# Attention scores contracted over 32 rows per head, one-part maximum and shared accumulators in an 8-core transformer block

## The chip, the cores and the metric

The kernel runs on the 8 cores of one Trainium2 chip. Each core takes 4 of the 32 samples and runs the same program; nothing is exchanged between cores. The metric is the device time in microseconds (us) of the slowest core.

## What is computed

A gated cross-attention over 64 channels and 256 positions, then a gated feed-forward layer with 8 experts of which each row uses 2:

```python
x = x + tanh(g_xattn) * xattn(layernorm(x), ctx)   # x, ctx: (32, 64, 256)
x = x + tanh(g_ffn)   * moe(layernorm(x))
# xattn, 8 heads of 8 channels, rotary position on q and k:
scores = einsum('bhtc,bhsc->bhts', q, k) / sqrt(8)
out = einsum('bhts,bhsc->bhtc', softmax(scores), v);  return Wo @ out + bo
# moe: top 2 of 8 gate scores, softmax over the two,
y += w_e * (silu(x @ W1[e].T) * (x @ W2[e].T)) @ W3[e].T      # 176 hidden units
```

## The kernel before

Two samples of 64 channels fill the 128 partitions (a pair, `p`); a core has 2 pairs. A pair has 16 heads (8 of each sample), handled in groups of 4 heads: 4 groups per pair, 8 groups (`n`) in all. Queries and keys are rotated, then split in a rounded part `kq_hi` and a rest `kq_lo`, both fp32r.

Work of one group `n`:

- `stack_k`, `stack_q` (L295, L304, two matmuls each): selection matrices `sel_r` with all 128 rows spread the group's 4 heads over 4 blocks of 32 partitions in `stk_bank`. A block has 24 used rows (high, high, rest against high, rest, high).
- ScalarE copies: `copy_q` (L587) for `qS`; `mask_k` (L593), once per head, for the head's 24 rows of `kM[.., h, :]`, a tile whose other rows of the head's copy are zero and whose rows 24 to 31 of the own block are one. The zeros come from three memsets (L882, L1003), the ones from L643.
- `score(n, h)` (L316): two matmuls contracting over 128 partitions, `qS` against `kM[.., h, :]`, into `s_bank[h % 2]`. VectorE's `row_max` (L765) reduces the bank to the negated maximum `negm`.
- `split_max` (L776, L779): VectorE writes the maximum as a bf16 value and a bf16 rest into rows 24 and 25 of each block of `mpl`. `add_max` (L326): two bf16 matmuls with `ident_b` transpose `mpl` and add it onto the stacked queries in `stk_bank`; ScalarE copies the sum to `qM` (`copy_qm`, L604).
- `score_t(n, h)` (L338): two matmuls, `kM` against `qM`, give the transposed scores minus the maximum in `st_bank[h % 2]`; ScalarE takes the exponential (`expo`, L610).
- `weigh(n, s)` (L352), twice 4 matmuls of 32 output rows, one per head, into `pv_bank`; `vE` holds the values and a column of ones, so the denominator comes along.
- `normalise(n, k)` in four VectorE steps: transpose out of `pv_bank` (L786), reciprocal (L789), product (L792), transpose into `att` (L796). `pv_bank` is free for the next group when step 0 is done.

After a pair's four groups, `project_out(p)` (L361, 4 matmuls of 64 output rows), the residual, its statistics, `norm_x1`, `turn_x2` (L368), `split_x2`, and the expert layer (`up` L376, `turn_h` L413, `down` L423, and their ScalarE and VectorE steps) follow. TensorE starts on the expert layer of pair 0 while group 7 is finished. GpSimd meanwhile splits the expert weights into rounded part and rest (L990, L992, L997, L999), as their DMAs land.

All orders are written out by hand; each engine runs its list in order and waits on semaphores. For groups 3 to 6 TensorE runs, per pass of the loop:

```python
score(n, 1); weigh(n - 3, 1); score_t(n - 1, 0); score(n, 2)
stack_k(n + 1); stack_q(n + 1); score(n, 3); score_t(n - 1, 1)
weigh(n - 2, 0); score_t(n - 1, 2); score(n + 1, 0); score_t(n - 1, 3)
add_max(n)
```

and VectorE runs `row_max(n, 0)`, `normalise(n-4, 3)`, `row_max(n, 1)`, `normalise(n-3, 0)`, `row_max(n, 2)`, `row_max(n, 3)`, `normalise(n-3, 1)`, `split_max(n, 0)`, `normalise(n-3, 2)`, `split_max(n, 1)`. After the loop VectorE does `residual(0)` and its statistics, `normalise(4, 3)`, steps 0 and 1 of group 5, `norm_x1(0)`, the rest of group 5, `split_x2(0)`, group 6, the routing of pair 0, `glu_u(0)`, group 7, and then the rest of the expert layer.

Of the kernel before, what the change touches and what calls it, by code (L numbers as in the profile page):

```python
# [30 lines left out]
P = 128  # L31
# [3 lines left out]
GROUPS = PAIRS * GPP  # L35
Q = P // GH
# [20 lines left out]
C_ALL = C_IOTA + E  # L57
# [25 lines left out]
def constants():  # L83
    out = np.zeros((P, C_ALL), np.float32)

    rows = ((0, 1), (2,), (0, 2), (1,))
    sel = np.zeros((GPP, GH, KCH, 4, P), np.float32)
    for kind in range(4):
        for j in range(GH):
            for r in rows[kind]:  # L90
                for c in range(KCH):
                    sel[:, j, c, kind, Q * j + r * KCH + c] = 1.0
    out[:, C_SEL:C_SEL + 4 * P] = sel.reshape(P, 4 * P)
    out[:, C_ID:C_ID + P] = np.eye(P, dtype=np.float32)
    out[:, C_IOTA:C_IOTA + E] = np.arange(E, dtype=np.float32)
    return out


def build(nc, x, ctx_in, w_proj, table_a, table_c, gates, w_o, w_up, w_down, out):
# [3 lines left out]
    with ExitStack() as stack:  # L103
# [6 lines left out]
        def sem(name):  # L110
# [5 lines left out]
        wo = sb("wo", [P, 2, C + 1])  # L116
# [4 lines left out]
        ident, iota8 = cst[:, C_ID:C_ID + P], cst[:, C_IOTA:C_IOTA + E]  # L121
        gts = sb("gts", [P, 2])
        sel_r = sb("sel_r", [P, 4, GPP, P], F32R)
        ident_b, zeros_b = sb("ident_b", [P, P], BF16), sb("zeros_b", [P, 512], BF16)
# [14 lines left out]
        qS = sb("qS", [P, KBUF, T], F32R)  # L139
        kM = sb("kM", [P, KBUF, GH, T], F32R)  # L140
        qM = sb("qM", [P, 2, T], F32R)
        negm = sb("negm", [P, 2, GH, TC])
        mpl = sb("mpl", [P, 2, TC, P], BF16)
        probs = sb("probs", [P, 2, GH, TC, T])
        oT = sb("oT", [P, 2, T])
        rden = sb("rden", [P, 2, T // Q, 1])
        att = sb("att", [P, PAIRS, GPP, T])
# [107 lines left out]
        def _(pe):  # L255
# [26 lines left out]
            def stack_k(n):  # L282
                p, g = n // GPP, n % GPP
                if p == 0:
# [3 lines left out]
                if n < GPP:  # L288
                    pe.wait_ge(sel_ready, g + 1)
                if n == 1:  # L290
                    pe.wait_ge(k_masked, GH)
                if n >= 2:
                    pe.wait_ge(qm_copied, n - 1)
                for part, src in enumerate((kq_hi, kq_lo)):
                    mm = pe.matmul(k_stack(n), sel_r[:, 2 + part, g, :], src[:, p, 0, :],  # L295
                                   start=(part == 0), stop=(part == 1))
                mm.then_inc(k_stacked, 1)

            def stack_q(n):

                p, g = n // GPP, n % GPP
                for part, src in enumerate((kq_hi, kq_lo)):
                    pe.wait_ge(rope[p], 2 * ROPE if p else 2 * ROPE - 2 + part)
                    mm = pe.matmul(stk_bank[n % 2][:, 0:T], sel_r[:, part, g, :], src[:, p, 1, :],  # L304
                                   start=(part == 0), stop=(part == 1), skip_group_check=True)
                mm.then_inc(q_stacked, 1)
# [23 lines left out]
            def score_t(n, h):  # L330
# [4 lines left out]
                if 4 * n + h >= 2:  # L335
                    pe.wait_ge(exp_done, 4 * n + h - 1)
                for s in range(TC):
                    mm = pe.matmul(st_bank[h % 2][:, s * T:(s + 1) * T], kM[:, n % KBUF, h, s * P:(s + 1) * P],  # L338
                                   qM[:, n % 2, :], start=True, stop=True)
                mm.then_inc(scored_t, 1)  # L340

            def weigh(n, s):

                p, g = n // GPP, n % GPP
                if s == 0:
                    pe.wait_ge(exp_done, 4 * n + 4)
                    if n == 0:
                        pe.wait_ge(v_copied, PAIRS)
                    if n >= 1:
                        pe.wait_ge(norm_steps, 4 * n - 3)  # L350
                for j in range(GH):
                    mm = pe.matmul(pv_bank[Q * j:Q * j + Q, 0:T], vE[:, p, s, g * GH + j, :],  # L352
                                   probs[:, n % 2, j, s, :], start=(s == 0), stop=(s == TC - 1))
# [3 lines left out]
            def project_out(p):  # L357
                pe.wait_ge(norm_steps, 4 * GPP * (p + 1))
                for g in range(2):
                    for b in range(2):  # L360
                        mm = pe.matmul(aux[b * C:(b + 1) * C, 0:T], wo[:, g, 0:C], att[:, p, 2 * b + g, :],  # L361
                                       start=(g == 0), stop=(g == 1))
# [78 lines left out]
            for g in range(2):  # L441
                for b in range(2):
                    mm = pe.matmul(s_bank[1][b * C:(b + 1) * C, 0:1], wo[:, g, 0:C], wo[:, g, C:C + 1],
                                   start=(g == 0), stop=(g == 1))
# [118 lines left out]
        def _(act):  # L563
            def copy_sel(g):
                rows = slice(g * GH * KCH, (g + 1) * GH * KCH)
# [524 lines left out]
```

## Time and profile before

| | us |
|---|---|
| median of 3 runs (lowest, highest) | 93.02 (92.83, 93.74) |
| profiled execution, span of its slowest core (core 2) | 91.3 |
| spans of the 8 cores in it | 88.1 to 91.3 |

The profile shows one execution. Its span runs from the first to the last instruction of a core; the measured time holds about 1.7 us more around it (93.02 minus 91.3). In a row of the timeline the first number is the start in the span and the second the length; "x2" joins two instructions. A matmul of plain f32 operands stands in the trace as two, one of fp32r as one: `weigh`'s 4 are 8 there. A matmul's length includes its passage through the array, so the distance between starts says more about throughput than the length does. PE is TensorE's matmul, PEld its weight load, DVE is VectorE, ACT is ScalarE, POOL is GpSimd.

### The profile page before, as it was taken

The page shows a single profiled execution, that of the slowest core. Times are in us where ns is not written, and L with a number is a line of the kernel's source. Part 1 is how long each engine was busy: PE and PEld are TensorE (multiplying, and loading weights), DVE is VectorE, ACT ScalarE, POOL GpSimd, SP SyncE. Part 2 cuts the span into 40 slices and gives each one's busy share as a digit, 9 for nine tenths or more (in the row PEclk, how much of TensorE's full clock was granted, in tenths as well). Part 3 has the DMA queues.
Part 4 walks back from the last instruction along what each step waited for, and adds up shares of the span by engine and source line. Part 5 has one row for each costly group of instructions (what it writes and reads, how often), then busy time and mean ns, then how long its engine had stood idle before and what let it go on. Part 6 is the DMA issues. An engine that isn't in the chain of part 4 may idle for free.

```text
span 91.3 us, 1667 instructions; the slowest of 8 cores (88.1 to 91.3 us)
## 1 busy us (share of the span) xinstructions
PE 77.0 (84%) x548; PEld 60.0 (66%) x549; DVE 70.5 (77%) x170; ACT 51.9 (57%) x115; POOL 46.0 (50%) x53
## 2 busy tenths in 40 slices
PE   4941999677979496987989899999999999999970
PEld 1321887646947273755757455587888999999960
DVE  5329893498598989999998977899999778759420
ACT  6590692795799397896989956823203441034300
POOL 7537359389999999999910004991008400000000
PEclk9997557997599999999999999999999999999999
DMA  1698980000035545555510000000000000001001
GB/s 50 141 243 249 310 288 20 0 0 0 0 67 127 151 148 154 158 158 157 124 42 0 0 0 0 7 0 0 0 0 0 7 0 0 0 0 57 4 0 57
DMA packets 3463, 6.20 MB, mean 68 GB/s; under 512 B 512, under 2 KB 1664, under 8 KB 3456
## 3 DMA queue, kind: packets, MB, share of 16 engines
q1 hardware_dynamic: 3456, 6.11, 24.1%
q8 instruction: 4, 0.07, 0.3%
q14 instruction: 3, 0.02, 0.1%
HBM read 5.85 MB, written 0.26 MB: 67 GB/s over the span
## 4 chain that ended last, share of the span: by engine, by line
PE 45%; DVE 32%; issue 7%; ACT 6%; DMA 4%; POOL 1%; SPq 1%; ACTq 0%; DVEq 0%; POOLq 0%
DVE negm L765 7%; DVE mpl L776 6%; PE s_bank L316 5%; PE pv_bank L423 4%; PE aux L423 4%; PE s_bank L376 4%; PE stk_bank L376 4%; PE st_bank L338 4%; DVE mpl L779 4%; DMA xt<-in_x_dram 4%; PE pv_bank L352 4%; PE st_bank L264 3%; ACT kM L593 2%; ACT probs L610 2%; PE st_bank L413 2%
## 5 line engine op out<-in xcount | busy, mean ns | idle before, releaser
L765 DVE TENSOR_REDUCE negm<-s_bank 128x2 f32<-128x512 f32 x32 | 21.5, 682 | 5.0 <-PE s_bank L316 4.5
L610 ACT ACTIVATE probs<-st_bank 128x512 f32<-128x512 f32 x32 | 18.4, 594 | 3.7 <-PE st_bank L338 3.3
L316 PE MATMUL s_bank<-kM,qS 128*128 128x256 f32 x64 | 14.2, 308 | 1.8 <-DVE negm L765 0.8
L338 PE MATMUL st_bank<-qM,kM 128*128 128x256 f32 x64 | 14.8, 321 | 0.6 <-ACT probs L610 0.6
L338 PEld LDWEIGHTS st_bank<-qM,kM 128*128 128x128 f32 x64 | 10.2, 202 | 6.3 <-issue 3.8
L992 POOL TENSOR_TENSOR wup_lo<-w_raw,wup_hi 128x704 fp32r<-128x704 f32 (+1 forms) x8 | 13.7, 1711 | 0.7
L593 ACT ACTIVATE kM<-stk_bank 24x256 fp32r<-24x256 f32 x32 | 11.9, 372 | 2.5 <-PE stk_bank L295 1.9
L316 PEld LDWEIGHTS s_bank<-kM,qS 128*128 128x128 f32 x64 | 10.2, 199 | 3.2 <-ACT kM L593 2.4
L965 POOL TENSOR_SCALAR veps<-mv 128x1 f32<-128x1 f32 x4 | 1.0, 242 | 19.8 <-DVE mv L808 16.3
L352 PE MATMUL pv_bank<-probs,vE 128*32 128x256 f32 x128 | 10.0, 390 | 0.0
L635 ACT ACTIVATE hT_hi<-st_bank 128x512 fp32r<-128x512 f32 (+1 forms) x6 | 3.4, 563 | 7.5 <-PE st_bank L413 7.5
L999 POOL TENSOR_TENSOR wdn_lo<-w_raw,wdn_hi 128x704 fp32r<-128x704 f32 x4 | 6.9, 1718 | 0.3
L990 POOL TENSOR_SCALAR wup_hi<-w_raw 128x704 fp32r<-128x704 f32 (+1 forms) x8 | 6.3, 792 | 0.0
L264 PE MATMUL st_bank<-xn,wp 128*128 128x256 f32 x8 | 3.2, 522 | 3.3 <-DVE xn L728 3.3
L776 DVE CAST mpl<-negm 128x8 bf16<-128x8 f32 x8 | 5.9, 732 | 0.1
L326 PE MATMUL stk_bank<-ident_b,mpl 128*128 128x128 bf16 x16 | 2.3, 224 | 4.1 <-DVE mpl L779 4.1
L604 ACT ACTIVATE qM<-stk_bank 128x256 fp32r<-128x256 f32 x8 | 3.1, 383 | 3.5 <-PE stk_bank L326 3.4
L873 DVE TENSOR_TENSOR hT_lo<-st_bank,hT_hi 128x512 fp32r<-128x512 f32 (+1 forms) x6 | 3.8, 640 | 1.2 <-ACT hT_hi L635 1.2
L326 PEld LDWEIGHTS stk_bank<-ident_b,mpl 128*128 128x128 bf16 x16 | 0.9, 97 | 5.8 <-DVE mpl L779 5.3
L264 PEld LDWEIGHTS st_bank<-xn,wp 128*128 128x128 f32 x8 | 1.8, 256 | 3.9 <-issue 3.7
L566 ACT ACTIVATE sel_r<-cst 32x512 fp32r<-32x512 f32 x4 | 2.5, 627 | 3.3 <-DMA cst<-in_table_c_dram 3.2
L628 ACT ACTIVATE rot_a<-s_bank 128x352 f32<-128x352 f32 x4 | 1.8, 459 | 4.4 <-PE s_bank L376 4.4
(123 smaller groups left out, 194.0 us busy)
## 6 DMA issues: line engine op xcount, KB each, us to landing
w_raw<-in_w_up_dram SPq DMA_DIRECT2D x6, 352.0 KB, 3.5
w_raw<-in_w_down_dram SPq DMA_DIRECT2D x4, 352.0 KB, 3.1
w_raw<-in_w_up_dram SPq DMA_DIRECT2D x2, 356.0 KB, 6.8
cst<-in_table_c_dram SPq DMA_DIRECT2D x1, 324.0 KB, 5.9
tab<-in_table_a_dram SPq DMA_DIRECT2D x1, 258.5 KB, 4.7
ct<-in_ctx_dram SPq DMA_DIRECT2D x2, 128.0 KB, 3.7
xt<-in_x_dram SPq DMA_DIRECT2D x2, 128.0 KB, 4.3
out_dram<-res SPq DMA_DIRECT2D x2, 128.0 KB, 1.7
```

The lines of the kernel that those rows point to most:

```text
L264: pe.matmul(to[:, r * T:(r + 1) * T], wp[:, 2 * i + r, :], src, start=True, stop=True).then_inc(done, 1)
L316: mm = pe.matmul(s_bank[h % 2][:, t * T:(t + 1) * T], qS[:, n % KBUF, t * P:(t + 1) * P], kM[:, n % KBUF, h, :], start=True, stop=True)
L338: mm = pe.matmul(st_bank[h % 2][:, s * T:(s + 1) * T], kM[:, n % KBUF, h, s * P:(s + 1) * P], qM[:, n % 2, :], start=True, stop=True)
L352: mm = pe.matmul(pv_bank[Q * j:Q * j + Q, 0:T], vE[:, p, s, g * GH + j, :], probs[:, n % 2, j, s, :], start=(s == 0), stop=(s == TC - 1))
L376: mm = pe.matmul(to, a[i](k), b[j](k), start=(first and n == 0 and k == 0), stop=(last and n == 2 and k == KD - 1))
L423: mm = pe.matmul(y_bank[p][:, 0:T], a[:, j % HBUF, i * P:(i + 1) * P], w[:, b0 + i, :], start=(b0 + i == 0 and m == 0), stop=(b0 + i == FC ...
L593: nc.scalar.activation(kM[rows, n % KBUF, j, :], k_stack(n)[rows], ACT.Identity).then_inc(k_masked, 1)
L610: nc.scalar.activation(probs[:, n % 2, h, :, :].rearrange("p s t -> p (s t)"), st_bank[h % 2][:], ACT.Exp, scale=SCALE).then_inc(exp_done, 1)
L765: nc.vector.tensor_reduce(negm[:, n % 2, h, :], s_bank[h % 2][:].rearrange("p (t s) -> p t s", t=TC), AX.X, ALU.max, negate=True).then_inc ...
L776: nc.vector.tensor_copy(hi, src).then_inc(m_split, 1)
L992: nc.gpsimd.tensor_tensor(up_piece(wup_lo, i), load_raw(i), up_piece(wup_hi, i).bitcast(F32), ALU.subtract).then_inc(up_split, 1)
L999: nc.gpsimd.tensor_tensor(dn_piece(wdn_lo, i), load_raw(UP_LOADS + i), dn_piece(wdn_hi, i).bitcast(F32), ALU.subtract).then_inc(dn_split, 1)
```

## The change

1. **Contraction over the head's rows.** `kM`, its memsets, its ones and the 32 `mask_k` copies are gone. One copy per group, `copy_qk`, takes the whole `stk_bank` (512 columns) to `qkS`, with a bias of one in row 24 of each block. `score` and `score_t` name 24 and 25 partitions from partition 32h on instead of 128; `stack_k` and `stack_q` name the 32 partitions of their group, and `sel_r` needs one copy instead of four and no memset.
2. **One maximum.** `row_max` writes straight into row 24 of `mpl`, now fp32r; `split_max` and `negm` are gone, and `add_max` multiplies fp32r instead of bf16.
3. **Two groups per accumulator.** `vE` places the values of odd groups 8 columns further, with their own column of ones; two groups add up in one `pv_bank` region. `normalise(r, k)` runs once per two groups: the product covers 128x128 instead of 128x64. In VectorE's list it stands in even passes (steps 0, 1, 2) and odd passes (step 3), for r = n // 2 - 2. After the loop all four steps of r = 2 (groups 4 and 5) come before `norm_x1(0)`, and all four of r = 3 where group 7's stood. `project_out` has 2 matmuls instead of 4, and so has the one-off product with the value bias (L443).

```diff
-                pe.wait_ge(k_masked, 4 * n + h + 1)
+                rows = slice(Q * h, Q * h + MROW)
                 if h == 0:
-                    pe.wait_ge(q_copied, n + 1)
+                    pe.wait_ge(qk_copied, n + 1)
...
-                    mm = pe.matmul(s_bank[h % 2][:, t * T:(t + 1) * T], qS[:, n % KBUF, t * P:(t + 1) * P],
-                                   kM[:, n % KBUF, h, :], start=True, stop=True)
+                    mm = pe.matmul(s_bank[h % 2][:, t * T:(t + 1) * T], qkS[rows, n % KBUF, 0, t * P:(t + 1) * P],
+                                   qkS[rows, n % KBUF, 1, :], start=True, stop=True)
...
-                pe.wait_ge(m_split, 2 * n + 2)
+                pe.wait_ge(reduced, 4 * n + 4)
...
-                    mm = pe.matmul(stk_bank[n % 2][:, t * P:(t + 1) * P], mpl[:, n % 2, t, :], ident_b[:],
+                    mm = pe.matmul(stk_bank[n % 2][:, t * P:(t + 1) * P], mpl[:, n % 2, t, :], ident_r[:],
...
-                    mm = pe.matmul(st_bank[h % 2][:, s * T:(s + 1) * T], kM[:, n % KBUF, h, s * P:(s + 1) * P],
-                                   qM[:, n % 2, :], start=True, stop=True)
+                    mm = pe.matmul(st_bank[h % 2][:, s * T:(s + 1) * T], qkS[rows, n % KBUF, 1, s * P:(s + 1) * P],
+                                   qM[rows, n % 2, :], start=True, stop=True)
...
+            def copy_qk(n):
+                act.wait_ge(stacked, n + 1)
...
+                nc.scalar.activation(qkS[:, n % KBUF].rearrange("p k t -> p (k t)"), stk_bank[n % 2][:], ACT.Identity,
+                                     bias=one_row).then_inc(qk_copied, 1)
...
+                nc.vector.tensor_reduce(mpl[:, n % 2, :, Q * h + MROW], s_bank[h % 2][:].rearrange("p (t s) -> p t s", t=TC),
+                                        AX.X, ALU.max, negate=True).then_inc(reduced, 1)
...
+                first, last_one = n % SLOTS == 0 and s == 0, n % SLOTS == SLOTS - 1 and s == TC - 1
...
             residual(0)
             residual_stats(0)
-            normalise(GPP, 3)
-            normalise(GROUPS - 3, 0)
-            normalise(GROUPS - 3, 1)
+            for k in range(4):
+                normalise(REGIONS - 2, k)
             norm_x1(0)
```

## Rows read from the trace of the kernel before

**Rows 1.** The page, part 1: busy time, share of the span, instructions
```profile
PE 77.0 (84%) x548; PEld 60.0 (66%) x549; DVE 70.5 (77%) x170; ACT 51.9 (57%) x115; POOL 46.0 (50%) x53
```

**Rows 2.** Spans and mean granted TensorE clock of two cores
```profile
core 0: 88.6 us, clock 0.995
...
core 2: 91.3 us, clock 0.944
```

**Rows 3.** Timeline of core 2, the eight `add_max`, PE rows (start, length)
```profile
20.80 0.28 PE L326 MATMUL stk_bank<-ident_b,mpl 128*128 128x128 bf16 x2 [0.29 <-DVE mpl L779]
...
31.44 0.28 PE L326 MATMUL stk_bank<-ident_b,mpl 128*128 128x128 bf16 x2 [1.29 <-DVE mpl L779]
...
46.22 0.29 PE L326 MATMUL stk_bank<-ident_b,mpl 128*128 128x128 bf16 x2 [0.31 <-DVE mpl L779]
50.30 0.28 PE L326 MATMUL stk_bank<-ident_b,mpl 128*128 128x128 bf16 x2
55.34 0.28 PE L326 MATMUL stk_bank<-ident_b,mpl 128*128 128x128 bf16 x2
```

**Rows 4.** The same of core 0, its `add_max(0)` and `add_max(2)`
```profile
20.03 0.28 PE L326 MATMUL stk_bank<-ident_b,mpl 128*128 128x128 bf16 x2 [0.28 <-DVE mpl L779]
...
28.45 0.28 PE L326 MATMUL stk_bank<-ident_b,mpl 128*128 128x128 bf16 x2
```

**Rows 5.** Stretch 20 to 25 us, core 2: busy, clock (PEclk), DMA share, GB/s
```profile
20.00:25.00 5.00, 4.29 (x20) 3.85 (x21) 3.67 (x7) 3.38 (x10) 4.75 (x7) 0.66 0.00 0
```

**Rows 6.** Timeline of core 2, one pass of the loop (n = 4)
```profile
36.65 0.47 PE L316 MATMUL s_bank<-kM,qS 128*128 128x256 f32 x2
...
37.05 0.64 PE L352 MATMUL pv_bank<-probs,vE 128*32 128x256 f32 x8
...
37.62 0.50 PE L338 MATMUL st_bank<-qM,kM 128*128 128x256 f32 x2
...
37.96 0.40 PE L316 MATMUL s_bank<-kM,qS 128*128 128x256 f32 x2
...
38.20 0.28 PE L295 MATMUL stk_bank<-kq_hi,sel_r 128*128 128x256 f32 x1
...
38.20 0.19 PEld L295 LDWEIGHTS stk_bank<-kq_lo,sel_r 128*128 128x128 f32 x1
...
39.06 1.71 POOL L992 TENSOR_TENSOR wup_lo<-w_raw,wup_hi 128x704 fp32r<-128x704 f32 x1
...
39.84 0.98 DVE L776 CAST mpl<-negm 128x8 bf16<-128x8 f32 x1
```

**Rows 7.** Groups by line and shape, core 2: busy us, mean ns | idle before
```profile
L765 DVE TENSOR_REDUCE negm<-s_bank 128x2 f32<-128x512 f32 x32 | 21.5, 682 | 5.0 <-PE s_bank L316 4.5
L610 ACT ACTIVATE probs<-st_bank 128x512 f32<-128x512 f32 x32 | 18.4, 594 | 3.7 <-PE st_bank L338 3.3
...
L604 ACT ACTIVATE qM<-stk_bank 128x256 fp32r<-128x256 f32 x8 | 3.1, 383 | 3.5 <-PE stk_bank L326 3.4
...
L792 DVE TENSOR_TENSOR oT<-oT,rden 128x64 f32<-128x64 f32 x8 | 1.9, 236 | 0.1
...
L573 ACT ACTIVATE rot_a<-aux,tab 128x256 f32<-128x256 f32 x1 | 0.5, 473 | 0.0
```

**Rows 8.** Chain that ended last, core 2, 14 to 21 us (start, length)
```profile
14.34 0.52 PE s_bank L443 x8
...
16.72 0.71 PE s_bank L316 x4
...
18.60 1.30 DVE negm L765 x2
...
20.15 0.59 DVE mpl L779
```

**Rows 9.** Timeline of core 2, VectorE after the loop
```profile
56.56 0.45 DVE L786 STREAM_TRANSPOSE oT<-pv_bank 128x256 f32<-128x256 f32 x1 [0.58 <-PE pv_bank L352]
...
57.16 0.46 DVE L812 TENSOR_SCALAR xn<-x,mv,rstd 128x256 f32<-128x256 f32 x1
```

More of the change, by code:

```diff
@@ L35 @@
 GROUPS = PAIRS * GPP
+SLOTS = 2
+REGIONS = GROUPS // SLOTS
 Q = P // GH
@@ L95, in constants @@
     out[:, C_IOTA:C_IOTA + E] = np.arange(E, dtype=np.float32)
+    out[MROW::Q, C_ONE] = 1.0
     return out
@@ L283, in stack_k @@
                 p, g = n // GPP, n % GPP
+                rows = slice(Q * g, Q * g + Q)
                 if p == 0:
@@ L357, in project_out @@
             def project_out(p):
[L358 to L362, printed above, removed]
+                pe.wait_ge(norm_steps, 8 * (p + 1))
+                for b in range(2):
+                    mm = pe.matmul(aux[b * C:(b + 1) * C, 0:T], wo[:, 0:C], att[:, 2 * p + b, :], start=True, stop=True)
                 mm.then_inc(o_done, 1)
@@ L440, in _ @@
             pe.wait_ge(small_in, 32)
[L441 to L444, printed above, removed]
+            for b in range(2):
+                mm = pe.matmul(s_bank[1][b * C:(b + 1) * C, 0:1], wo[:, 0:C], wo[:, C:C + 1], start=True, stop=True)
             mm.then_inc(bv_projected, 1)
@@ L638, in _ @@
             nc.scalar.activation(table_loaded[:], powers[:], ACT.Exp)
-            act.wait_ge(k_zeroed, KBUF)
-            for j in range(GH):
-                rows = slice(Q * j, Q * j + Q)
-                last = nc.scalar.activation(kM[rows, :, j, :], kM[rows, :, (j + 1) % GH, :].bitcast(F32), ACT.Identity, bias=1.0)
-            last.then_inc(k_ones, 1)
-            act.wait_ge(cst_in, 16)
-            act.wait_ge(sel_zeroed, 1)
-            for g in range(GPP):
-                copy_sel(g)
+            copy_sel()
             act.wait_ge(small_in, 32)
@@ L651, in _ @@
             copy_rope(0)
-            act.wait_ge(k_ones, 1)
-            mask_k(0, 0)
-            mask_k(0, 1)
-            copy_q(0)
-            mask_k(0, 2)
-            mask_k(0, 3)
+            copy_qk(0)
             copy_rope(1)
-            copy_q(1)
-            for j in range(GH):
-                mask_k(1, j)
+            copy_qk(1)
             for p in range(PAIRS):
@@ L675, in _ @@
                 expo(n - 1, 0)
-                copy_q(n + 1)
-                mask_k(n + 1, 0)
+                copy_qk(n + 1)
                 expo(n - 1, 1)
-                mask_k(n + 1, 1)
                 expo(n - 1, 2)
@@ L684, in _ @@
             copy_qm(last - 1)
-            mask_rest(last)
             expo(last - 2, 3)
@@ L781, in normalise @@
[L781 to L796 removed]
+                if n == 0 and h == 0:
+                    dve.wait_ge(m_zeroed, 1)
@@ L880, in _ @@
             nc.vector.memset(zeros_b[:], 0.0).then_inc(zeros_ready, 1)
-            for i in range(KBUF - 1):
-                nc.vector.memset(kM[:, i].bitcast(F32), 0.0).then_inc(k_zeroed, 1)
             norm_stats(0)
@@ L1002, in _ @@
             nc.gpsimd.memset(powers[:], -0.5).then_inc(pool_consts, 1)
-            nc.gpsimd.memset(kM[:, KBUF - 1].bitcast(F32), 0.0).then_inc(k_zeroed, 1)
-            nc.gpsimd.memset(sel_r[:].bitcast(F32), 0.0).then_inc(sel_zeroed, 1)
             pool.wait_ge(pool_consts, 1)
             inverse_root(0, ln1, root1, mv, veps, rstd)
-            nc.gpsimd.memset(vE[:], 1.0).then_inc(v_ones, 1)
+            nc.gpsimd.memset(vE[:], 0.0).then_inc(v_zeroed, 1)
+            pool.wait_ge(v_zeroed, 1)
+            pairs = vE[:].rearrange("p n t (a s j) q -> p (n t a) s j q", s=SLOTS, j=GH)
+            for i in range(SLOTS):
+                last = nc.gpsimd.memset(pairs[:, :, i, :, SLOTS * KCH + i], 1.0)
+            last.then_inc(v_ones, 1)
             pool.wait_ge(rope[0], 4)
```

167 lines of the change are left out of this document (65 added, 102 removed).

## The prediction

> **What bounds the kernel now.** I read the page's shares first: TensorE 84%, VectorE 77% [rows 1]. Neither fills the span, so the shares say only that both matter. Then the spans of all cores: core 2 takes 91.3 us at a mean clock of 0.944, core 0 88.6 at 0.995 [rows 2]. Eight cores run one program, so 2.7 us of the slowest core is not work but its clock. The stretches of 5 us show where: between 20 and 25 us core 2 had 0.66 of full clock [rows 5], which is a stay at the 1.2 GHz level of the two (1.2 and 2.4). From `add_max(0)` to `add_max(2)` core 2 takes 31.44 - 20.80 = 10.64 us [rows 3] and core 0 28.45 - 20.03 = 8.42 [rows 4]. The slow clock costs the slowest core 2.2 us there.
>
> Next the pass of the loop, between successive `add_max`. While GpSimd splits weights, three passes take 46.22 - 31.44 = 14.78 us, 4.9 each, and `add_max(2)` alone waited 1.29 us for the split [rows 3]. When GpSimd is done, it is 50.30 - 46.22 = 4.08 us, and `add_max` then waited for nothing [rows 3]. So 4.08 is TensorE's own time, and the slow passes are set by VectorE. The timeline names the cause: the 8-column cast L776 takes 0.98 us from 39.84 and ends with the GpSimd operation that ran from 39.06 for 1.71 [rows 6]. `split_max` waits for GpSimd, and everything in VectorE's list behind it, and `add_max`, waits with it. After `add_max(7)` at 55.34 [rows 3] about 36 us of the other half follow.
>
> **The start.** The chain from 14.34 on is L443, the two stacks, masks and `qS`, then `score(0, 0)` at 16.72 [rows 8]. L443 takes 0.52 us for 8 trace rows; half remain: -0.26. From the end of L443 (14.86) to 16.72 are 1.86 us. After: four stack matmuls, 0.12 us from start to start (the `score` pair starts at 37.96, L295 at 38.20 [rows 6]), 0.47; the passage of the last, 0.28 - 0.11 = 0.17; `copy_qk`. Its price: the same 128x512 out of the bank takes 594 ns as `expo`; a bias operand costs 473 - 383 = 90 ns at 256 columns (L573 against L604) [rows 7]; so 0.68 us, bounds 0.59 and 0.78. With 0.2 us for the two hand-overs it is 1.53: -0.33. The row maxima of group 0 end at 18.60 + 1.30 = 19.90 and the split's second half starts at 20.15 and ends with 20.74 [rows 8]; without it VectorE goes on 0.84 earlier, and `add_max(0)` waits only for `score(1, 1)`, about 0.4 us behind the last maximum. I take -0.5. So `add_max(0)` moves from 20.80 to about 19.7.
>
> **Groups 1 and 2.** Row maxima of group 1 on VectorE, 4 x 0.68 = 2.7 us [rows 7], start at 19.3, with a gap of an estimated 0.3 for `score(1, 3)`, which stands behind `add_max(0)`, a warm-up matmul and the stacks; they end near 22.4. `score(2, 1)` waits for the last of them and stands before `add_max(1)`: hand-over, 0.24 for the pair and 0.16 for a change of shape (below) make 23.0. Group 2 is a TensorE pass. On core 0 the two groups took 8.42 with full clock; without group 1's split (its waits) I get 3.3 + 4.2 = 7.5, `add_max(2)` at 27.2 against 31.44. This takes full clock for granted: TensorE's idle time before 20.8, in which it waited for maxima and split, shrinks by the 1.1 us above. That is a choice, and the first rival.
>
> **A pass on TensorE after.** The work is the same count except in `add_max`. What changes is which part of the array is named. The rows of the pass [rows 6] price a change of shape: `score` starts at 36.65 and `weigh`, which names 32 columns, at 37.05: 0.40 instead of 0.24 (37.96 to 38.20), +0.16. `weigh` itself takes 0.57 until `score_t` at 37.62, where two streams of 4 concurrent matmuls should take 0.43, +0.14; then `score_t` takes 0.34 to 37.96 instead of 0.24, +0.10. A way in and out costs 0.40. Now `add_max` alone is of full height between row-tiled neighbours: +0.40 per pass. Its bf16 pair spans 0.28 [rows 3], an fp32r pair at 256 columns 0.40 [rows 6]: +0.12 (no row shows fp32r at 128 columns; bounds 0 and 0.35, an estimate of three times this). Serial sum: 4.08 + 0.52 = 4.60. Against that, neighbours in different row blocks may overlap, as `weigh`'s four column blocks do: six neighbour pairs per pass, at most 0.107 each (a 0.24 pair is two streams of about 0.11), -0.64. No row shows row blocks, so the ends are 3.96 and 4.60 (4.83 with the slow fp32r). I take 4.5, near the serial end, because weight loads follow each other at 0.12 us, as slow as the streams, and may not overlap. Four passes (3 to 6): 18.0.
>
> **VectorE and ScalarE after.** VectorE per pass: 2.73 for the maxima, half of two transposes of 0.45 [rows 9], a reciprocal of 0.15 (57.01 to 57.16 [rows 9]) and the product, together 3.4 us; the product, 236 ns at 64 columns [rows 7], is taken at 0.30 and is bounded by twice 236. It is below 4.5. Only this product reads two SBUF tiles and can wait for GpSimd, once in two passes. It delays `row_max(n, 3)` and `add_max(n)` behind it. Up to 1.7 us [rows 6], but it has about 0.5 us of slack before TensorE comes to `add_max`; I take +0.2 for each of two even passes with GpSimd at work: 18.4 in all, `add_max(6)` at 45.6 against 50.30. ScalarE: 4 x 0.59 + 0.68 + 0.38 = 3.4 us, where before four masks and `qS` stood in place of the 0.68; no bound. In the last pass (5.04 before, 50.30 to 55.34) TensorE waited for exponentials behind the masks; half of `project_out(0)` goes. I take 4.2: `add_max(7)` at 49.8, that is 5.5 us earlier.
>
> The Trainium skill, SBUF — State Buffer, section "Who interferes with whom", says that a VectorE operation with two SBUF inputs blocks against a GpSimd operation reading SBUF, while a reduction never contends. The trace agrees: the cast ends when L992 does, and the row maxima keep 682 ns.
>
> **After the loop.** Here the change costs. `norm_x1(0)` started 0.60 us behind the transpose of 56.56 (57.16) [rows 9], with only the reciprocal between. Now the product and the second transpose lie before it, 0.30 + 0.45: +0.75 (0.60 to 0.92 with the product's bounds). TensorE's `turn_x2(0)` and thus `up(0, 0)` wait for it, and the routing after that. Group 6's normalisation, dropped, lay between there and the routing on VectorE, but the routing also needs `up(0, 0)`, which is late by the same 0.75; `project_out(1)` is shorter, but `norm_x1(1)` stands at the end of VectorE's list, late too. Nothing gives it back. With the shape changes around `add_max(7)`: +1.0.
>
> **Sum** for core 2: -5.5 + 1.0 = -4.5. Span 91.3 - 4.5 = 86.8; the profiled execution has 1.7 us around it to the median of 93.02, so 88.5.
>
> **Rivals.**
> - *Faster, but a core falls to 1.2 GHz again* (chance 0.27). For it: TensorE still waits for the four maxima of group 0, 2.7 us, with little to do. Against: core 0 ran the same list without a fall [rows 2, 4], and less idle time follows. It gives back 2.2 of the 5.5, less what waits anyway: 90.3. If all overlap comes as well, it is nearer 88.
> - *Row blocks overlap fully and the late `norm_x1(0)` is absorbed* (0.15): four passes at 4.0 instead of 4.5, -2.0, held up by VectorE's product to about -1.2, and -0.7: 86.6.
> - *Slower: weight loads no longer run ahead* (0.12). Before, the load at 38.20 runs beside the matmul starting at 38.20 [rows 6]. If in row-tiled form a load into the row block in use must wait for the stream in it, each second matmul of a pair and three of the stacks pay about 0.19 (the load), 11 per pass, 2.1 us, in 8 groups 17 us: 105. It decides from about 0.05 us each on: 11 x 8 x 0.05 = 4.4 eats the gain.
> - *Slower: TensorE's clock stays at the lower level through the attention* because only a quarter of the array's rows is at work (0.04): of 4.5 us a pass 20 streams of 0.12 and `weigh`'s 0.86, 3.3 us, double; 8 x 3.3 gives above 110.
> - *No effect to speak of* (0.07): a mode change around `add_max` of 0.8 instead of 0.4 and no overlap make a pass 5.0, four passes +2.0, and a fall of the clock +1.8: 92.3.
>
> The Trainium skill, TensorE: Matmul & The Clock Gate, section "Part 3: Packing small matmuls", states that weight loads overlap running matmuls only where the row group differs, which is the third rival's rule; by it the time would be 105. For full height the trace speaks against it: both have the same rows and start together. No run here shows it for row blocks yet. The same section would have row blocks run concurrently, the second rival.
>
> **Chances.** Forecast 0.35, rivals as given. A change of over 1% (0.9 us, about what a measurement of this kernel can tell from no change) means under 92.1 or over 93.9. Faster 0.77, within 1% 0.07, slower 0.16. The range for 8 in 10 reaches from just under the second rival, 86.0, to just over the last, 92.5; it leaves out the two slow rivals, 0.16.
>
> **What would show it.** Right: `add_max(0)` near 19.7; passes of 4.4 to 4.7 in all groups, the same with and without GpSimd at work; `add_max` 0.4 to 0.5 us dearer in starts; `norm_x1(0)` about 1.35 us behind the transpose; a clock of 1.00 from 20 to 25 us. Wrong: starts of two matmuls of one head further apart than 0.12 us, passes under 4.2 (overlap), long waits of the product L792, or a `norm_x1(0)` that TensorE does not wait for.

## The result: 10% slower, and the profile after

The changed kernel takes 103.22 us (median of 4 runs, 102.87 to 103.25) beside 93.38 us of the kernel before on the same chip (92.83 to 93.81): a ratio of 1.104, 95% interval 1.095 to 1.112. The forecast was 88.5 us in a range of 86.0 to 92.5; it named the wrong sign. Every ratio here and below is against the kernel before on the same chip. In some executions of any of these kernels the cores of one die are at a lower clock and slower; a ratio compares only executions without that, so it is not the quotient of two medians.

The page of the changed kernel: busy times, then the granted clock of TensorE in 40 slices of 2.5 us.

```profile
PE 91.0 (90%) x536; PEld 64.7 (64%) x537; DVE 58.4 (58%) x136; ACT 38.3 (38%) x78; POOL 43.2 (43%) x53
...
PEclk9995569555555555555555555555699999999999
```

Against [rows 1] everything that the change promised to the other engines has come: VectorE works 58.4 us instead of 70.5, ScalarE 38.3 instead of 51.9. TensorE has 12 instructions fewer and works 14 us longer. The second line says why: 21 slices in a row of 5, half of full clock. All eight cores do it, with mean clocks of 0.697 to 0.746; two of them:

```profile
core 2: 101.3 us, clock 0.697
...
core 5: 97.1 us, clock 0.736
```

Before, core 2 had 0.944 and core 0 had 0.995 [rows 2]. Stretches of 5 us of core 2 (busy time of TensorE, its weight loads, VectorE, ScalarE, GpSimd; then the granted clock):

```profile
15.00:20.00 5.00, 4.76 (x23) 3.03 (x23) 3.19 (x7) 2.77 (x8) 3.83 (x6) 0.80 0.00 0
20.00:25.00 5.00, 4.60 (x24) 3.68 (x24) 2.80 (x5) 2.64 (x5) 4.75 (x8) 0.50 0.00 0
...
35.00:40.00 5.00, 5.00 (x34) 3.34 (x36) 2.78 (x6) 2.49 (x5) 4.83 (x5) 0.50 0.52 141
...
70.00:75.00 5.00, 5.00 (x34) 3.87 (x33) 3.97 (x19) 1.08 (x3) 0.00 (x0) 0.74 0.00 0
75.00:80.00 5.00, 5.00 (x34) 4.37 (x33) 4.46 (x13) 1.46 (x4) 1.48 (x3) 1.00 0.00 0
```

From about 18 to 72 us TensorE is at its 1.2 GHz level, and through the passes of the loop it is busy all the while: between 35 and 40 us, 5.00 of 5. [rows 5] showed one stretch at 0.66 on one core; here the clock does not come back while the engine works without a pause. The low level begins with the first attention groups, in which `score` and `score_t` name 24 and 25 rows, and it ends some 5 us behind the last `score_t` of 67.47, when full-height matmuls follow each other again (0.74, then 1.00). The `add_max` of groups 0, 2, 5, 6 and 7, in the timeline of TensorE:

```profile
20.40 0.69 PE L321 MATMUL stk_bank<-ident_r,mpl 128*128 128x128 f32 x2
...
29.75 0.69 PE L321 MATMUL stk_bank<-ident_r,mpl 128*128 128x128 f32 x2
...
47.53 0.69 PE L321 MATMUL stk_bank<-ident_r,mpl 128*128 128x128 f32 x2
53.22 0.69 PE L321 MATMUL stk_bank<-ident_r,mpl 128*128 128x128 f32 x2
59.10 0.69 PE L321 MATMUL stk_bank<-ident_r,mpl 128*128 128x128 f32 x2
```

Beside [rows 3] the changed kernel is 0.40 us ahead at `add_max(0)` and still 1.69 ahead at `add_max(2)` (there 31.44), then 1.31, 2.92 and 3.76 behind at groups 5, 6 and 7. The lead at `add_max(2)` comes from the stretch at 0.66 that core 2 of the kernel before had. Core 0, which kept its clock before, has `add_max(2)` at 28.47 in the changed kernel against 28.45 [rows 4], and `add_max(7)` at 58.26 against 52.64: no lead, then 5.6 behind. On core 2 a pass takes 53.22 - 47.53 = 5.69 us at one place and 59.10 - 53.22 = 5.88 at the next; the five passes from 29.75 on average 5.87. The rest of the loss lies behind the loop: from `add_max(7)` to the end 101.3 - 59.1 = 42.2 us where 91.3 - 55.3 = 36.0 were. Inside a pass (timeline of TensorE):

```profile
37.14 1.08 PE L349 MATMUL pv_bank<-probs,vE 128*32 128x256 f32 x8
38.15 0.58 PE L334 MATMUL st_bank<-qM,qkS 25*128 25x256 f32 x1
38.15 0.58 PE L311 MATMUL s_bank<-qkS 24*128 24x256 f32 x1
38.16 0.58 PE L290 MATMUL stk_bank<-kq_hi,sel_r 32*128 32x256 f32 x1
38.17 0.58 PE L311 MATMUL s_bank<-qkS 24*128 24x256 f32 x1
38.53 0.41 PE L334 MATMUL st_bank<-qM,qkS 25*128 25x256 f32 x1
...
38.54 0.41 PE L290 MATMUL stk_bank<-kq_lo,sel_r 32*128 32x256 f32 x1
...
38.76 0.41 PE L299 MATMUL stk_bank<-kq_hi,sel_r 32*128 32x256 f32 x1
38.97 0.41 PE L299 MATMUL stk_bank<-kq_lo,sel_r 32*128 32x256 f32 x1
```

Four matmuls on four row blocks start within 0.02 us: this is the overlap for which no row of before existed. The same rows show its price at the lower level: two streams of 256 columns in one block follow each other at 0.21 us (38.76 to 38.97) instead of 0.12 [rows 6], and `weigh` takes 1.01 until the next start instead of 0.57.

Behind the loop (timeline of core 2, VectorE, GpSimd and TensorE):

```profile
61.59 0.45 DVE L738 STREAM_TRANSPOSE oT<-pv_bank 128x256 f32<-128x256 f32 x1 [2.79 <-PE pv_bank L349]
...
62.36 0.91 DVE L745 TENSOR_TENSOR oT<-oT,rden 128x128 f32<-128x128 f32 x1
63.22 1.70 POOL L943 TENSOR_TENSOR wdn_lo<-w_raw,wdn_hi 128x704 fp32r<-128x704 f32 x1
...
63.68 1.39 DVE L765 TENSOR_SCALAR xn<-x,mv,rstd 128x256 f32<-128x256 f32 x1
...
65.12 0.69 PE L363 MATMUL aux<-cst,xn 128*128 128x128 f32 x2 [1.85 <-DVE xn L765]
```

`norm_x1(0)` starts 63.68 - 61.59 = 2.09 us behind the transpose, before 0.60 [rows 9], and it is longer: 1.39 instead of 0.46, because it now runs into the GpSimd operation of 63.22, as the product ran into the one before. TensorE waited 1.85 us for it. On cores 4 and 5 it misses that operation and takes 0.38.

### The profile page after: what moved, and what is told of

It reads as the page before. It is cut to its first block, busy times and chain, and to the rows that moved or that the text cites. A ratio compares the mean times of both kernels' runs of the same rounds, so it can differ in the third digit from the quotient of the medians.

```text
span 101.3 us, 1542 instructions; the slowest of 8 cores (97.1 to 101.3 us)
## 1 busy us (share of the span) xinstructions
PE 91.0 (90%) x536; PEld 64.7 (64%) x537; DVE 58.4 (58%) x136; ACT 38.3 (38%) x78; POOL 43.2 (43%) x53
## 4 chain that ended last, share of the span: by engine, by line
PE 83%; DVE 7%; DMA 4%; issue 1%; POOL 1%; SPq 1%; ACT 1%; POOLq 0%
PE pv_bank L349 14%; PE st_bank L334 13%; PE s_bank L311 10%; PE s_bank L371 10%; PE stk_bank L371 8%; PE stk_bank L321 4%; PE pv_bank L418 4%; PE aux L418 4%; DMA xt<-in_x_dram 4%; PE st_bank L260 3%; PE st_bank L408 2%; PE stk_bank L299 2%; DVE xn L689 2%; PE aux L260 2%; PE pv_bank L273 2%; PE stk_bank L290 2%
## 5 line engine op out<-in xcount | busy, mean ns | idle before, releaser
L730 DVE TENSOR_REDUCE mpl<-s_bank 128x2 fp32r<-128x512 f32 x32 | 21.9, 692 | 17.5 <-PE s_bank L311 17.1
L311 PE MATMUL s_bank<-qkS 24*128 24x256 f32 x64 | 21.2, 472 | 0.6 <-DVE mpl L730 0.4
L334 PEld LDWEIGHTS st_bank<-qM,qkS 25*128 25x128 f32 x64 | 13.3, 307 | 11.3 <-issue 11.1
L334 PE MATMUL st_bank<-qM,qkS 25*128 25x256 f32 x64 | 19.5, 489 | 0.0
L349 PE MATMUL pv_bank<-probs,vE 128*32 128x256 f32 x128 | 16.5, 613 | 0.0
L311 PEld LDWEIGHTS s_bank<-qkS 24*128 24x128 f32 x64 | 14.1, 296 | 3.1 <-DVE mpl L730 1.4
L581 ACT ACTIVATE qkS<-stk_bank,cst 128x512 fp32r<-128x512 f32 x8 | 5.5, 686 | 2.5 <-PE stk_bank L299 2.5
L321 PE MATMUL stk_bank<-ident_r,mpl 128*128 128x128 f32 x16 | 5.5, 445 | 0.0
L371 PE MATMUL s_bank<-wup_hi,xT_hi 128*128 128x352 f32 (+1 forms) x16 | 4.9, 389 | 0.0
L371 PE MATMUL s_bank<-wup_lo,xT_hi 128*128 128x352 f32 (+1 forms) x16 | 4.5, 367 | 0.0
```

The lines of the kernel that those rows point to most:

```text
L311: mm = pe.matmul(s_bank[h % 2][:, t * T:(t + 1) * T], qkS[rows, n % KBUF, 0, t * P:(t + 1) * P], qkS[rows, n % KBUF, 1, :], start=True, st ...
L334: mm = pe.matmul(st_bank[h % 2][:, s * T:(s + 1) * T], qkS[rows, n % KBUF, 1, s * P:(s + 1) * P], qM[rows, n % 2, :], start=True, stop=True)
L371: mm = pe.matmul(to, a[i](k), b[j](k), start=(first and n == 0 and k == 0), stop=(last and n == 2 and k == KD - 1))
L730: nc.vector.tensor_reduce(mpl[:, n % 2, :, Q * h + MROW], s_bank[h % 2][:].rearrange("p (t s) -> p t s", t=TC), AX.X, ALU.max, negate=True ...
```

## Experiments

The theories have letters. **A**: the clock falls because the matmuls of the attention name only 24, 25 or 32 rows. **B**: it falls because of the fp32r `add_max`, or because VectorE and ScalarE have fewer operations. **C**: the changed kernel would be slow even at full clock. **D**, set up after `mask_s32`: what lowers the clock, or costs the time, is the many changes between forms of the array (which rows and columns a matmul names). The new order of VectorE behind the loop was a question of its own.

**`m23`: parts 2 and 3 alone.** The changed kernel with `kM`, its masks and full-height `score`, `score_t` and stacks put back.

```diff
-                    mm = pe.matmul(s_bank[h % 2][:, t * T:(t + 1) * T], qkS[rows, n % KBUF, 0, t * P:(t + 1) * P],
-                                   qkS[rows, n % KBUF, 1, :], start=True, stop=True)
+                    mm = pe.matmul(s_bank[h % 2][:, t * T:(t + 1) * T], qS[:, n % KBUF, t * P:(t + 1) * P],
+                                   kM[:, n % KBUF, h, :], start=True, stop=True)
```

> Undoes the contraction over the head's rows (masked keys, full height again) and keeps the single maximum and the shared accumulator. Theory A (TensorE's clock stays at 1.2 GHz because the score matmuls name 24 of 128 rows): clock at the upper level from 25 to 60 us, a pass near 4.2 us, about 90.5 us in all. Theory B (the clock falls because of the fp32r add_max, or because fewer VectorE and ScalarE operations change when TensorE is busy): clock at 0.5 through the attention, over 100 us. Theory C (the changed kernel would be slow even at full clock): about 93.

91.35 us, ratio 0.990 (0.983 to 0.997). Its stretches have the clock back, with the same engine just as busy:

```profile
30.00:35.00 5.00, 5.00 (x48) 3.90 (x47) 3.70 (x6) 4.88 (x12) 4.83 (x5) 1.00 0.55 136
```

48 matmuls in 5 us, where the changed kernel does 34. `m23` keeps the fp32r `add_max` and the fewer VectorE operations, so these do not lower the clock.

**`p1`: part 1 alone,** on the kernel before, which keeps `split_max`, four normalisation steps a group and the bf16 `add_max`.

```diff
-                    mm = pe.matmul(s_bank[h % 2][:, t * T:(t + 1) * T], qS[:, n % KBUF, t * P:(t + 1) * P],
-                                   kM[:, n % KBUF, h, :], start=True, stop=True)
+                    mm = pe.matmul(s_bank[h % 2][:, t * T:(t + 1) * T], qkS[rows, n % KBUF, 0, t * P:(t + 1) * P],
+                                   qkS[rows, n % KBUF, 1, :], start=True, stop=True)
```

> The contraction over the head's rows alone, with the two-part maximum and one group per accumulator as before. Theory A: clock 0.5 from about 21 us to the end of the attention, 102 to 105 us. Theory B: clock above 0.9, at or under 93 us.

103.6 us, ratio 1.123 (1.118 to 1.129):

```profile
40.00:50.00 10.00, 8.64 (x59) 4.63 (x58) 8.35 (x18) 5.39 (x10) 5.32 (x5) 0.50 0.34 89
```

The loss is all in part 1, and the other parts together are a small gain; theory B is out. Theory C stays open, as no kernel with part 1 ran at full clock. But part 1 removes masks, merges copies and narrows matmuls at once; the next kernels separate these.

**`mask_both32` and `mask_s32`: only the rows that are named.** `m23` with all its masks, copies and stacks; `score` and `score_t` name the head's 24 or 25 rows of the masked tiles, in `mask_s32` `score` alone.

```diff
-                    mm = pe.matmul(s_bank[h % 2][:, t * T:(t + 1) * T], qS[:, n % KBUF, t * P:(t + 1) * P],
-                                   kM[:, n % KBUF, h, :], start=True, stop=True)
+                    mm = pe.matmul(s_bank[h % 2][:, t * T:(t + 1) * T], qS[rows, n % KBUF, t * P:(t + 1) * P],
+                                   kM[rows, n % KBUF, h, :], start=True, stop=True)
```

> Masked keys, all copies and all orders of the kernel with parts 2 and 3; only score and score_t name the head's 24 and 25 partitions instead of 128 (the other rows of the masked tile are zero, so the result is the same). The stacks stay at full height. Theory A (named rows decide the clock): 0.5 from about 21 us to the end of the attention, 100 to 104 us. Rival: it was the missing mask copies, the single wide copy or the tiled stacks; then the clock stays up and the time is 88 to 91 us.

> The same with only score at 24 rows and score_t at full height: half of the dose. Theory A with a share to be reached: either the clock stays up, then overlap of neighbours may save up to 0.3 us a pass and it comes to 88 to 91 us, or it falls as with both, 100 us or more. A clock that is up in some stretches and down in others would say that the share lies near what is needed.

`mask_both32` takes 109.02 us, ratio 1.182 (1.173 to 1.192):

```profile
30.00:40.00 10.00, 10.00 (x60) 5.59 (x60) 4.36 (x7) 7.02 (x16) 9.66 (x9) 0.50 0.50 144
```

The same work from the same buffers, with two slices narrower, costs 17.7 us against `m23` (another chip; 19% by the two ratios) and brings the half clock with it. The rival, masks, copies or tiled stacks, is out. `mask_s32` is slower still, 119.95 us, ratio 1.294 (1.277 to 1.311), although fewer of its matmuls are narrow: half of the dose already takes the clock to 0.50 on every core, and a time as long as this was not expected. Its timeline of TensorE:

```profile
39.47 0.58 PE L296 MATMUL stk_bank<-kq_hi,sel_r 128*128 128x256 f32 x1
39.85 0.41 PE L296 MATMUL stk_bank<-kq_lo,sel_r 128*128 128x256 f32 x1
...
43.08 0.80 PE L340 MATMUL st_bank<-qM,kM 128*128 128x256 f32 x2
43.80 0.79 PE L318 MATMUL s_bank<-kM,qS 24*128 24x256 f32 x2
```

Each narrow pair stands between full-height ones, so nothing overlaps, and a pair takes 0.72 us from start to start, where two streams at the lower level are 0.42. At half clock the changes of form cost too; that leaves room for theory D.

**`mask_both64`: 64 rows instead of 24 and 25.**

```diff
-                rows = slice(Q * h, Q * h + MROW)
+                rows = slice(2 * Q * (h // 2), 2 * Q * (h // 2) + 2 * Q)
```

> score and score_t name 64 partitions (the head's block and its neighbour, whose keys are masked), half of the array's height. Theory A: more rows, so the clock is up for more of the attention than with 24; between 89 and 100 us. If any tiled form counts as little, 100 us or more.

108.51 us (104.0 to 109.8; no ratio, as the cores differ too much in clock), slower than the 89 to 100 us that theory A had given. Nowhere else did one list of instructions run at clocks so far apart:

```profile
core 3: 93.3 us, clock 0.890
...
core 7: 104.8 us, clock 0.772
```

More rows brought the clock back for part of the time: core 2 is at 0.50 between 25 and 35 us and at 1.00 between 40 and 55, core 7 stays at 0.50 from 30 to 60. The higher the mean clock of a core, the shorter, by and large, its span. 64 rows don't hold the clock either.

**`shape4`: the changes of form without the narrow work.** `m23` with four matmuls of 32 rows and 8 columns in each of the passes 3 to 6, that go into no result.

```diff
+            def change():
+                pe.matmul(aux[:, 0:8], zeros_b[0:Q, 0:P], zeros_b[0:Q, 0:8], start=True, stop=True)
```

> Masked keys with parts 2 and 3, all work at full height, plus four matmuls per pass over 32 rows and 8 columns of zeros, in four places of passes 3 to 6: the same number of changes of shape as the run with only score at 24 rows. Theory A: the clock stays up; each change costs about 0.4 us, so 4 passes by 1.6 us, 95 to 99 us. Theory D: the clock falls to 0.5 in those passes, 105 us or more.

94.39 us, ratio 1.016 (1.004 to 1.028). Two of its `add_max`, four passes apart, and a stretch:

```profile
29.08 0.34 PE L330 MATMUL stk_bank<-ident_r,mpl 128*128 128x128 f32 x2
...
50.21 0.33 PE L330 MATMUL stk_bank<-ident_r,mpl 128*128 128x128 f32 x2
```

```profile
40.00:50.00 10.00, 10.00 (x81) 6.79 (x81) 6.06 (x13) 8.62 (x20) 5.92 (x5) 1.00 0.39 105
```

(50.21 - 29.08) / 4 = 5.28 us a pass, against (41.02 - 24.11) / 4 = 4.23 in `m23` from its `add_max` of groups 1 to 5: 0.26 us for each way in and out, its little matmul included. The clock stays at 1.00, and the time is just under the 95 to 99 us expected, which had priced a change at 0.4. Theory D falls as to the clock: at full clock these changes of form cost their quarter of a microsecond and no more.

**`full4` and `row4`: more work for TensorE in the changed kernel.** Four zero matmuls of 512 columns behind each `add_max` but the last, of 128 rows in one and 32 in the other.

```diff
+            def extra(n):
+                for _ in range(n):
+                    pe.matmul(aux[:], zeros_b[:, 0:P], zeros_b[:], start=True, stop=True)
```

> The changed kernel with four more matmuls of zeros behind each add_max but the last, full height (128 rows, 512 columns), into a free bank. They are added work, and the result does not use them. Theory A: the stretches hold more full-height work, the clock comes back in part or whole; if whole, about 90 us although TensorE has 0.85 us more to do per pass; if not, 110. A theory in which the fall comes from idle time at the start alone gives no return of the clock, 110.

> The same four extra matmuls per add_max, but over 32 rows instead of 128: same columns, same places. Theory A: clock stays at 0.5, 105 to 110 us. If the columns streamed or TensorE's busy time decide and not the rows, it does the same as the full-height ones.

114.21 us, ratio 1.234 (1.218 to 1.250), and 113.08 us (110.53 to 113.22). Neither brings the clock back, though one adds full-height streams:

```profile
30.00:40.00 10.00, 10.00 (x64) 5.28 (x62) 4.16 (x6) 4.90 (x9) 9.66 (x9) 0.50 0.57 144
```

So they don't tell 128 rows from 32. Theory A had expected the clock back at least in part in `full4`; that was a miss.

**`probe`: narrow matmuls by themselves.** A kernel that computes nothing of the reference and writes zeros: TensorE multiplies zeros in bf16 without a pause, full-height series between series of 80 in one 32-row block, 320 over the four blocks in turn, 80 of 64 rows, and two mixtures (a full-height pair with 8, or with twice 256, columns of 32 rows).

```diff
+            for _ in range(80):
+                tile(0, 32)
+            full(60)
+            for _ in range(80):
+                for b in range(4):
+                    tile(b, 32)
```

> Computes nothing of the reference (it writes zeros): it runs stretches of bf16 matmuls of zeros without any wait, and only TensorE's clock is read. 60 of full height and 512 columns stand between: (1) 80 over 32 rows in one row block, (2) 320 over the four row blocks in turn, four banks, (3) 80 over 64 rows, (4) 60 times a full-height pair of 256 columns and one of 32 rows and 8 columns, (5) 40 times a full-height pair and a pair of 32 rows, 256 columns each. Theory A (named rows): the clock falls in (1), is higher in (2) and (3), stays up in (4). Theory D (the changes of shape let the array run empty): it stays up in (1), (2), (3) and falls in (4) and (5).

Stretches of 10 us (busy time of TensorE, weight loads, VectorE, GpSimd; clock), and the two series in the timeline:

```profile
30.00:40.00 10.00, 10.00 (x25) 3.27 (x23) 0.00 (x0) 0.00 (x0) 0.50 0.00 0
...
50.00:60.00 10.00, 10.00 (x46) 4.54 (x46) 0.00 (x0) 0.00 (x0) 0.98 0.00 0
...
70.00:80.00 10.00, 9.84 (x182) 4.57 (x176) 0.00 (x0) 0.00 (x0) 1.00 0.01 2
...
100.00:110.00 10.00, 10.00 (x47) 4.21 (x47) 0.00 (x0) 0.00 (x0) 1.00 0.00 0
...
170.00:180.00 10.00, 10.00 (x64) 3.43 (x62) 0.00 (x0) 0.00 (x0) 1.00 0.00 0
```

```profile
16.60 31.36 PE L256 MATMUL s_bank<-zeros_b 32*128 32x512 bf16 x80
...
62.39 0.38 PE L256 MATMUL s_bank<-zeros_b 32*128 32x512 bf16 x2
62.39 0.38 PE L256 MATMUL st_bank<-zeros_b 32*128 32x512 bf16 x2
```

This is theory A with nothing else about. An engine that is busy 10.00 of 10 us with one block of 32 rows is granted half of its clock; full height (50 to 60 us), all four blocks at once (70 to 80) and 64 rows (100 to 110) are granted all of it, and so were both mixtures. But theory A in this form does not say where the limit lies. The second mixture (170 to 180 us) streams half of its columns through 32 rows and keeps 1.00; `mask_s32` has `score` alone narrow, 8 of the 20 matmuls that `score`, `score_t` and the stacks make in a pass, and is at 0.50. The attention at 64 rows lost the clock and the changed kernel overlaps its blocks in part, and both fell to 0.50, while the probe's series of 64 rows and of four blocks did not. The probe has bf16 zeros and no waits, the attention fp32r data and short waits for other engines; which of these matters was not tried. So it is shown that the narrow rows cost the attention its clock, and not how many rows would keep it.

**`rows_tail` and `mask_tail`: `norm_x1(0)` back in its old place,** ahead of the product, in the changed kernel and in `m23`.

```diff
-            for k in range(4):
-                normalise(REGIONS - 2, k)
+            normalise(REGIONS - 2, 0)
+            normalise(REGIONS - 2, 1)
             norm_x1(0)
+            normalise(REGIONS - 2, 2)
+            normalise(REGIONS - 2, 3)
```

> The changed kernel with norm_x1(0) back in front of the product and second transpose of groups 4 and 5. The changed kernel's TensorE waited 1.85 us for it. If that order is a cost of its own beside the clock: 1.5 to 3 us less, 100.5 to 101.5 us. If the slow clock hides it: 103.

> Masked keys with parts 2 and 3, and norm_x1(0) back in front of the product and the second transpose of groups 4 and 5. If the late norm_x1(0) is what cost in the tail (1.56 us of idle TensorE before turn_x2, followed by a stretch at the lower clock), this gives 1.5 to 3 us: 88.5 to 90 us. If the tail is bound elsewhere, 91.3 as without it.

`rows_tail` takes 101.36 us, ratio 1.094 (1.084 to 1.104), with the same passes and the same half clock. Its VectorE behind the loop:

```profile
62.02 0.45 DVE L738 STREAM_TRANSPOSE oT<-pv_bank 128x256 f32<-128x256 f32 x1 [2.79 <-PE pv_bank L349]
...
62.68 0.32 DVE L765 TENSOR_SCALAR xn<-x,mv,rstd 128x256 f32<-128x256 f32 x1
62.91 0.86 DVE L745 TENSOR_TENSOR oT<-oT,rden 128x128 f32<-128x128 f32 x1
```

`norm_x1(0)` is 0.66 us behind the transpose and takes 0.32, and now only the product waits for GpSimd, with nobody behind it. The median is 1.9 us below that of the changed kernel, on another chip; the intervals of the two ratios overlap a little (1.084 to 1.104 and 1.095 to 1.112), so it is the rows that carry this reading. `mask_tail` took 90.74 us (89.07 to 92.2), too scattered for a ratio; `tail_again` below is the same kernel.

**`max_only` and `slots_only`: part 2 alone and part 3 alone on the kernel before.**

```diff
-                pe.wait_ge(m_split, 2 * n + 2)
+                pe.wait_ge(reduced, 4 * n + 4)
...
-                nc.vector.tensor_reduce(negm[:, n % 2, h, :], s_bank[h % 2][:].rearrange("p (t s) -> p t s", t=TC), AX.X,
-                                        ALU.max, negate=True).then_inc(reduced, 1)
+                nc.vector.tensor_reduce(mpl[:, n % 2, :, Q * h + MROW], s_bank[h % 2][:].rearrange("p (t s) -> p t s", t=TC),
+                                        AX.X, ALU.max, negate=True).then_inc(reduced, 1)
```

> Part 2 alone on the kernel before: single fp32r maximum, full height, one group per accumulator. If split_max's waits for GpSimd were what made the slow passes: passes of 4.2 us instead of 4.9, 2 to 4 us less, 89.5 to 91.5 us. If VectorE stays the bound because of the eight normalisations: 92 to 93.

> Part 3 alone on the kernel before: shared accumulator and one normalisation per two groups, two-part maximum, masked keys, the changed order after the loop. Kept: split_max and its waits for GpSimd. If the order after the loop costs what it cost with parts 2 and 3 together and the split still waits: 92 to 94 us, no gain or a small loss. If halving the normalisation alone relieves VectorE: 90 to 91 us.

`max_only` takes 89.69 us, ratio 0.967 (0.958 to 0.976): the fastest of the kernels here together with `tail_again`. Its `add_max`, of groups 2 and 6:

```profile
29.33 0.33 PE L325 MATMUL stk_bank<-ident_r,mpl 128*128 128x128 f32 x2
...
46.06 0.33 PE L325 MATMUL stk_bank<-ident_r,mpl 128*128 128x128 f32 x2
```

(46.06 - 29.33) / 4 = 4.18 us a pass while GpSimd splits weights; before it was 4.9, and 4.08 only with GpSimd done [rows 3]. The maxima no longer stand behind a cast that waits for GpSimd, and no `add_max` waits. `slots_only` takes 94.59 us (94.23 to 100.01), ratio 1.018 (1.006 to 1.030): slower, with the late `norm_x1(0)` and with the splits still there. Part of it can be clock: the mean over the cores is 0.96 in the runs that the ratio compares, against 0.98 before.

**`max_again` and `tail_again`: which version is best.** The kernels of `max_only` and of `mask_tail` once more, in 5 rounds on one chip.

> Part 2 alone a second time, beside the next run and the kernel before: 89.5 to 90 us, ratio 0.965 to 0.975.

> Parts 2 and 3 with masked keys and norm_x1(0) in its old place, a second time: if part 3 adds anything to part 2 it is under 89.5 us; if the clock falls more often because TensorE waits less of VectorE, it stays at 90 to 91 us.

89.13 us, ratio 0.961 (0.953 to 0.968), and 89.98 us, ratio 0.963 (0.952 to 0.974). With `norm_x1(0)` in its place, part 3 adds nothing measurable to part 2. In its late place it costs: `m23` had 0.990 (0.983 to 0.997), and its interval does not touch that of `tail_again`. So the version to keep is part 2 alone; it beats the kernel before and the changed one.

## Why the prediction was wrong

**The step that failed is "A pass on TensorE after".** It priced every row of the pass by durations at 2.4 GHz, 4.5 us in all, and took for granted that a busy TensorE keeps them. The measured pass is 5.87 us at 1.2 GHz. The first rival did speak of the clock, but of one core that falls after waiting and loses 2.2 us; here all eight are at 0.50 through passes in which TensorE works without a pause. The right mechanism stood in the text as the fourth rival, with a chance of 0.04 and not one row for or against it. `p1`, `m23`, `mask_both32` and `probe` agree on it: with the work in 24 or 32 rows the granted clock is 0.50 although the engine is busy 8.64 (`p1`) to 10.00 of 10 us. The rival's price, above 110, was too high: it doubled every stream and let none run beside another, while the second rival's overlap of row blocks came true as well and gave part of it back. A pass was neither 4.5 nor 7.8 but between.

**"The start"** said `add_max(0)` at 19.7, measured 20.40: the gain of 1.1 came to 0.4, and the clock was already at 0.80 between 15 and 20 us. `copy_qk`, priced at 0.68 from two rows, takes 686 ns (L581). Groups of the page after, by line and shape (busy us, mean ns | idle before):

```profile
L730 DVE TENSOR_REDUCE mpl<-s_bank 128x2 fp32r<-128x512 f32 x32 | 21.9, 692 | 17.5 <-PE s_bank L311 17.1
L311 PE MATMUL s_bank<-qkS 24*128 24x256 f32 x64 | 21.2, 472 | 0.6 <-DVE mpl L730 0.4
```

The first line shows VectorE idle 17.1 us for TensorE's `score`, against 4.5 before [rows 7]: the bound went wholly to TensorE.

**Sizes of form and type.** A way in and out of a form was taken at 0.40 and measures 0.26 (`shape4`). The fp32r pair of `add_max` was taken at +0.12 and measures 0.34 instead of 0.28 at full clock (`max_only`, `m23`), +0.06. The reciprocal, read as 0.15 from the gap between two starts, lasts 0.20 before and 0.25 after. The product at 0.30 is 0.30 where GpSimd lets it (39.90 in the changed kernel), and 0.91 where not. The serial sum was thus some 0.2 us too high at full clock, which no kernel with part 1 ever had.

**Groups with GpSimd at work** were rightly read: the cast behind the GpSimd operation made the slow passes, and without it `max_only` runs them almost as fast as [rows 3] ran the one pass with GpSimd done, and has its `add_max(6)` at 46.06, where 50.30 was. The forecast took 45.6 for the whole change, and part 2 alone comes near it, but in part by luck: 50.30 is of the core that had been at 0.66. On core 4, at full clock in both kernels up to there, `add_max(6)` moves from 46.95 to 44.02, by 2.9 us and not 4.2.

**"After the loop"** had `norm_x1(0)` +0.75 late; it is +1.49 late (2.09 against 0.60) and 0.93 longer. The step counted the product and the transpose at their undisturbed lengths, although the rule it had just used (two SBUF inputs wait for GpSimd) applied to the product here, and `norm_x1(0)` was moved into the next GpSimd operation. The sentence that only the product can wait for GpSimd was wrong: `norm_x1(0)` reads one tile and waited too, and so does the cast of [rows 6], which the prediction showed for the rule on two inputs although it reads `negm` alone. The row that bears on two inputs is the product, 0.91 instead of 0.30. With the order restored TensorE no longer waits there, and the median is 1.9 us lower.

**The third rival** (weight loads that no longer run ahead) did not come. Loads of the changed kernel:

```profile
38.31 0.33 PEld L334 LDWEIGHTS st_bank<-qM,qkS 25*128 25x128 f32 x1
...
38.54 0.33 PEld L299 LDWEIGHTS stk_bank<-kq_hi,sel_r 32*128 32x128 f32 x1
38.76 0.33 PEld L299 LDWEIGHTS stk_bank<-kq_lo,sel_r 32*128 32x128 f32 x1
```

The loads of 38.54 and 38.76 start together with the streams of 38.54 (L290) and 38.76 (L299) in the same row block, and these streams still follow each other at 0.21 us. The load of 38.31, the second into a head's own block, starts 0.16 us behind the first (38.15), while that head's matmul of 38.15 still runs (0.58). Its stream follows only at 38.53, 0.38 behind the first, a spacing above the 0.12 that the prediction named as a sign of being wrong. But the full-height stacks of `mask_s32` stand 0.38 apart as well behind another form (39.47 and 39.85), so it does not come from the row block. The Trainium skill, TensorE: Matmul & The Clock Gate, section "Part 3: Packing small matmuls", lets loads overlap a running matmul only where the row group differs; these rows don't agree with it, as far as modelled ends allow. The same section has row blocks run concurrently, and with that the four starts within 0.02 us agree.

**What the parts are worth,** by the ratios against before: part 1 alone +12%, part 2 alone -3 to -4%, part 3 alone, with the late `norm_x1(0)`, +2%. Part 1's own gain (no masks, overlapping blocks) was seen only at half clock; whether it would be one at full clock stays open.

## What to carry to other kernels

Before matmuls of 128 rows are cut to a head's own 24 or 32, price the pass at both levels of TensorE's clock: here the cut removed no streams from TensorE, freed engines that were not the bound, and halved the clock for over 50 us. After such a change read the granted clock of the stretch first, and not the busy share, since an engine at half clock shows 5.00 of 5 us too. Look for the small operation that queues the critical ones behind another engine, as the 8-column cast did: the one-part maximum, which does without it, gave 3 to 4% alone.

## What the runs showed of the hardware

- TensorE, busy 10.00 of 10 us, was granted 0.50 with one 32-row block in use (20 to 48 us of the probe), 1.00 with four blocks in turn, with 64 rows, and with half of the columns in 32 rows; in the attention, narrowing two slices of an otherwise equal kernel took 1.00 down to 0.50, and one slice did too.
- In the changed kernel, zero matmuls at full height, 4 of 512 columns a pass, did not bring the clock back (`full4`, 0.50).
- Neighbours in different row blocks start together, though the code says nothing of it: 38.15 to 38.17 us for four of them.
- A change of form, in and out, costs 0.26 us at full clock (`shape4`, with its matmul of 8 columns).
- A VectorE operation of one SBUF tile and per-row operands (`norm_x1(0)`) also waits for GpSimd: 1.39 us instead of 0.32 to 0.46.
